# Sums of the attention accumulators moved from TensorE to GpSimd and DMA, with heads laid out as rows before the output projection

**Profiler page.** The page is one execution under the profiler, slowest core; times in us unless marked ns, Lnnn a source line. Parts: engine busy times, 40 slices in busy tenths (PEclk is TensorE's granted clock), DMA queues, the critical chain, the costliest instruction groups (busy, mean ns, idle before and its releaser), DMA issues.

```text
span 224.3 us, 3804 instructions; the slowest of 8 cores (221.4 to 224.3 us)
## 1 busy us (share of the span) xinstructions
PE 202.9 (90%) x1274; PEld 69.7 (31%) x1274; DVE 179.3 (80%) x244; ACT 163.1 (73%) x337; POOL 53.1 (24%) x137
## 2 busy tenths in 40 slices
PE   7595979998799999999999999999999999978774
PEld 7443643354122233223223222322232233212123
DVE  3669789979899989998998999899989989920103
ACT  3145453325889888897988898888979888988960
POOL 1567130364511111221111111112211111111000
PEclk9859699999999999999999999999999999999996
DMA  5931538930030312214030000000000000000001
GB/s 139 189 109 41 158 96 255 279 99 0 7 95 19 101 54 54 76 35 106 1 109 1 1 6 0 1 3 1 1 4 3 0 1 3 1 0 4 1 0 47
DMA packets 14073, 11.77 MB, mean 52 GB/s; under 512 B 2342, under 2 KB 13830, under 8 KB 14054
## 3 DMA queue, kind: packets, MB, share of 16 engines
q1 hardware_dynamic: 13030, 11.42, 19.1%
q0 software_dynamic: 1024, 0.11, 0.4%
HBM read 7.02 MB, written 4.19 MB: 50 GB/s over the span
## 4 chain that ended last, share of the span: by engine, by line
PE 75%; DVE 7%; ACT 7%; DMA 4%; issue 4%; SPq 1%; ACTq 0%; DVEq 0%
PE psO L893 28%; PE psE L875 22%; PE psM L801 12%; DMA x<-in_x 4%; PE psE L823 3%; ACT probs L701 3%; PE psE L845 3%; DVE pmax L544 3%; DVE xn L466 2%; PE psO L852 1%; PE psM L744 1%; ACT x L690 1%; PE psO L845 1%; PE psE L753 1%; DVE rest L475 1%
## 5 line engine op out<-in xcount | busy, mean ns | idle before, releaser
L544 DVE TENSOR_REDUCE pmax<-psM 128x1 f32<-128x1024 f32 x128 | 150.5, 1218 | 10.9 <-PE psM L801 9.9
L701 ACT ACTIVATE probs<-psE 128x512 f32<-128x512 f32 x244 | 127.4, 603 | 14.0 <-PE psE L875 11.5
L893 PE MATMUL psO<-probs,v_aug 128*30 128x512 f32 x512 | 68.1, 603 | 6.3 <-ACT probs L701 3.5
L875 PE MATMUL psE<-qM,kM 51*128 51x512 bf16 x244 | 71.6, 382 | 1.7 <-ACT probs L701 0.5
L801 PE MATMUL psM<-kM,qM 48*128 48x512 bf16 x256 | 62.3, 383 | 2.2 <-DVE pmax L544 2.2
L875 PEld LDWEIGHTS psE<-qM,kM 51*128 51x128 bf16 x244 | 17.8, 94 | 64.3 <-ACT probs L701 56.0
L419 POOL DMA_DIRECT2D qM<-m_rows x32 | 18.0, 564 | 58.9 <-ACT m_rows L680 57.0
L801 PEld LDWEIGHTS psM<-kM,qM 48*128 48x128 bf16 x256 | 14.3, 93 | 24.7 <-DVE pmax L544 17.6
L893 PEld LDWEIGHTS psO<-probs,v_aug 128*30 128x30 f32 x512 | 10.1, 106 | 23.4 <-issue 13.5
L402 POOL CAST m_parts<-rowmax 128x4 bf16<-128x4 f32 x16 | 3.0, 186 | 58.5 <-DVE rowmax L550 58.5
L665 ACT ACTIVATE hs<-psE,w_ffn 128x512 f32<-128x512 f32 x6 | 4.0, 686 | 8.2 <-PE psE L845 5.5
(11 more groups left out here) (109 smaller groups left out, 155.4 us busy)
## 6 DMA issues: line engine op xcount, KB each, us to landing
kM<-k_slots SPq DMA_DIRECT2D x32, 96.0 KB, 2.7
qM<-q_slots SPq DMA_DIRECT2D x16, 96.0 KB, 2.7
k_slots<-parts SPq DMA_DIRECT2D x4, 336.0 KB, 3.5
x<-in_x SPq DMA_DIRECT2D x4, 256.0 KB, 6.3
k_slots<-parts SPq DMA_DIRECT2D x4, 224.0 KB, 3.4
w_ffn<-in_w_ffn SPq DMA_DIRECT2D x1, 834.0 KB, 12.2
qM<-m_rows POOLq DMA_DIRECT2D x32, 3.0 KB, 1.7
k_slots<-parts SPq DMA_DIRECT2D x4, 112.0 KB, 3.8
```

Of the source, the lines that this page charges most:

```text
L544: dve.tensor_reduce(pmax[:, h % 2, qt, c:c + 1], psM[:, slot_of["max", m], :, :], AX.XY, ALU.max).then_inc(m_done, 1)
L701: act.activation(probs[:, n % NPB, :], ring(("scores", n)), ACT.Exp).then_inc(exp_done, 1)
L875: pe.matmul(ring(("scores", n)), kM[rows, h, s * P:(s + 1) * P], qM[rows, h, :], start=True, stop=True).then_inc(scores_ready, 1)
L893: mm = pe.matmul(psO[32 * g:32 * g + VROWS, :], v_aug[:, key_tile(s, n % 2), h // 2, w0:w0 + VROWS], probs[:, n % NPB, :], start=first, st ...
```

**Old kernel.**

| | before |
|---|---|
| time, median of 3 | 226.44 us |
| profiled execution, its own time | 226.11 us |
| its span, the slowest core (all: 221.4 to 224.3) | 224.3 us |
| PE busy | 202.9 us (90%), 1274 matmuls |
| DVE busy | 179.3 us (80%) |
| ACT busy | 163.1 us (73%) |
| Pool busy | 53.1 us (24%) |
| chain that ended last | PE 75%, DVE 7%, ACT 7% |

**Computes.**

```python
x = L0_attn_query                       # [2, 2048, 128]
xn = _layernorm(x)
# attention, 16 heads of 8
q = _split_heads(xn @ q_w.T + q_b, h) / math.sqrt(dh)
k = _split_heads(xn @ k_w.T + k_b, h)
v = _split_heads(xn @ v_w.T + v_b, h)
attn = softmax(einsum('bhqd,bhkd->bhqk', q, k))
ctx = einsum('bhqk,bhkd->bhqd', attn, v).transpose(0, 2, 1, 3).reshape(b, s, d)
attn_out = ctx @ out_w.T + out_b
# FFN: 8 low-rank experts over one base, the best two of a softmax gate
x = x + attn_out + ffn(xn)
```

**Modification.** The matmuls of `pair_sums` go. For each pair but the last, Pool moves two of the four partial sums to the partitions of the others and adds the four in three additions. DMAs that SyncE issues lay the 8 dims of each head as rows of `num`, and the head's denominator, repeated 8 times, as rows of `den`. DVE divides and adds the bias once for 14 heads. PE projects them before the last `products`. The last pair is summed by one matmul for each half of the queries, with weights that also carry its bias, and is projected into the same banks. Two accumulators are used in turn in place of eight, so ACT's `save` waits for Pool's sums of two pairs before. One load of weights (`w_end`) is new, and Pool no longer builds `sel`.

```diff
             def save(p):
                 act.wait_ge(pv_done, (p + 1) * 2 * (KT // PG))
-                act.copy(acc[p], psO[:]).then_inc(acc_saved, 1)
+                if p >= 2:
+                    act.wait_ge(sums_ready, p - 1)
+                act.copy(acc[p % 2], psO[:]).then_inc(acc_saved, 1)
...
-            def pair_sums(p, dst, js):
-                for j in range(GT)[js]:
-                    mm = pe.matmul(dst[:, j, :], acc[p][:, j * P:(j + 1) * P], sel[:], start=True, stop=True)
-                mm.then_inc(summed, 1)
...
+            def sum_groups(p):                                   # Pool
+                of = lambda t, g: t[32 * g:32 * g + VROWS, :]
+                src, out = acc[p % 2], sums[p % 2]
+                pool.wait_ge(acc_saved, p + 1)
+                if p >= 1:
+                    pool.wait_ge(sums_ready, p)
+                pool.tensor_copy(of(moved[0], 0), of(src, 1)).then_inc(moved_done, 1)
+                pool.tensor_copy(of(moved[1], 2), of(src, 3)).then_inc(moved_done, 1)
+                pool.wait_ge(moved_done, 2 * p + 2)
+                pool.tensor_tensor(of(moved[0], 0), of(src, 0), of(moved[0], 0), ALU.add).then_inc(sums_step, 1)
+                pool.tensor_tensor(of(moved[1], 0), of(src, 2), of(moved[1], 2), ALU.add).then_inc(sums_step, 1)
+                pool.wait_ge(sums_step, 2 * p + 2)
+                if p >= 2:
+                    pool.wait_ge(heads_placed[p % 2], 16 * 3 * (p // 2))
+                pool.tensor_tensor(out[:], of(moved[0], 0), of(moved[1], 0), ALU.add).then_inc(sums_ready, 1)
...
             for h in range(2, H):
                 cut(h)
                 send_rows(h)
+                if h % 2 and h >= 3:
+                    sum_groups((h - 3) // 2)
...
+            def place_heads(p):                                  # SyncE
+                sp.wait_ge(sums_ready, p + 1)
+                done = heads_placed[p % 2]
+                for e in range(2):
+                    r, c = 2 * DH * p + DH * e, V0 + VW * e
+                    sp.dma_start(num[r:r + DH, :], sums[p % 2][c:c + DH, :]).then_inc(done, 16)
+                ones = sums[p % 2][V0 + DH:VROWS:VW, :].unsqueeze(1).broadcast_to([2, DH, TQ])
+                sp.dma_start(den[2 * DH * p:2 * DH * (p + 1), :], ones).then_inc(done, 16)
...
-                    if sums_at(t) is not None:                   # PE, in two steps of every second head
-                        p, i = sums_at(t)
-                        take_bank(("sums", (p, i)))
-                        pe.wait_ge(acc_saved, p + 1)
-                        pair_sums(p, sums_of(ring(("sums", (p, i))), slice(0, GT)), tiles[i])
...
+            dve.reciprocal(den[0:AD, :], den[0:AD, :]).then_inc(den_ready, 1)
+            dve.tensor_tensor(ctxA[0:AD, :], num[0:AD, :], den[0:AD, :], ALU.mult).then_inc(ctxA_step, 1)
+            dve.tensor_scalar(ctxA[0:AD, :], ctxA[0:AD, :], vb[0:AD], None, ALU.add).then_inc(ctxA_ready, 1)
+            for i in range(2):
+                dve.wait_ge(last_summed, i + 1)
+                dve.reciprocal(rB[:, queries[i]], psE[32:BROWS, i, queries[i]]).then_inc(rB_ready, 1)
+                dve.tensor_tensor(ctxB[:, queries[i]], psE[0:2 * DH, i, queries[i]], rB[:, queries[i]], ALU.mult).then_inc(ctxB_ready, 1)
...
+            pe.wait_ge(ctxA_ready, 1)                            # PE, the end
+            for i in range(2):
+                for j in range(GT)[tiles[i]]:
+                    pe.matmul(out_bank[i][:, j, :], ctxA[0:AD, j * P:(j + 1) * P], out_w[0:AD], start=(j == tiles[i].start),
+                              stop=False, skip_group_check=True)
             products(NSTEP // 2 - 1)
             for i in range(2):
                 pe.wait_ge(last_saved, i + 1)
-                pair_sums(PAIRS - 1, last_sums[i], tiles[i])
+                pe.matmul(psE[0:BROWS, i, queries[i]], sums_w, acc[(PAIRS - 1) % 2][:, queries[i]], start=True,
+                          stop=True).then_inc(last_summed, 1)
             for i in range(2):
+                pe.wait_ge(ctxB_ready, i + 1)
                 for j in range(GT)[tiles[i]]:
-                    mm = pe.transpose(ctx_bank[i][:, j, :], ctx_tok[:, j, :], ident[:])
-                    mm = pe.matmul(out_bank[i][:, j, :], ctxT[:, j, :], out_w, start=True, stop=True)
+                    mm = pe.matmul(out_bank[i][:, j, :], ctxB[:, j * P:(j + 1) * P], end_w[0:2 * DH], start=False,
+                                   stop=True, skip_group_check=True)
                 mm.then_inc(projected, 1)
```

More of the change, by code:

```diff
@@ L72 @@
 Y_STEP = 1
-SUMS_AT = (5, 7)
 TAIL = NSTEP - STEPS - LEAD + 2
-FILL = 0
+AD = D - 2 * DH
+BROWS = 32 + 2 * DH
 PV_LAG = 2
@@ L92 @@
     "w_ffn": (("wi", F), ("lora_B", F), ("wo", FC * D), ("bi", FC), ("out_w", D)),
+    "w_end": (("sums_w", BROWS), ("end_w", D)),
     "w_rows": (("gate_b", E), ("bo", D), ("out_b", D)),
@@ L115, in due_at @@
     return t >= PV_LAG + 1 and (t - PV_LAG) % 2 == 1
-def sums_at(t):
-    h, s = divmod(t, STEPS)
-    return (h // 2 - 1, SUMS_AT.index(s)) if h and h % 2 == 0 and s in SUMS_AT else None
 def ring_order():
@@ L127, in ring_order @@
     for t in range(NSTEP):
-        order.append((t, ("scores", 2 * t)))
-        if sums_at(t) is not None:
-            order.append((t, ("sums", sums_at(t))))
-        order.append((t, ("scores", 2 * t + 1)))
+        order += [(t, 2 * t), (t, 2 * t + 1)]
     used, bank_of, after = {b: -1 for b in range(NEB)}, {}, {}
-    for k, (t, entry) in enumerate(order):
+    for k, (t, n) in enumerate(order):
         if t == TAIL:
@@ L137, in ring_order @@
         b = min(used, key=lambda c: (used[c], c))
-        bank_of[entry], after[entry] = b, order[used[b]][1] if used[b] >= 0 else None
+        bank_of[n], after[n] = b, order[used[b]][1] if used[b] >= 0 else None
         used[b] = k
@@ L164, in program @@
         wi, lora_b, bi, out_w = (weight(n) for n in ("wi", "lora_B", "bi", "out_w"))
+        sums_w, end_w = (weight(n) for n in ("sums_w", "end_w"))
         wo = weight("wo").rearrange("p (f d) -> p f d", f=FC)
         gate_row, bo_row, ob_row = (weight(n) for n in ("gate_b", "bo", "out_b"))
-        sel, sel2 = sb("sel", [P, PW]), sb("sel2", [P, 2, PW])
         wqs, qbs = sb("wqs", [P, D]), sb("qbs", [P, 1])
@@ L195, in program @@
         probs = sb("probs", [P, NPB, TQ])
-        acc = [x[:, i * GT:(i + 1) * GT, :].rearrange("p k d -> p (k d)") for i in range(NG)] + [rest[:, i, :] for i in range(NG)]
-        ctx_sum, rden = sb("ctx_sum", [P, GT, H * VW]), sb("rden", [P, GT, H])
-        ctx_tok, ctxT, out_tok = (xn[:, i * GT:(i + 1) * GT, :] for i in range(3))
+        quads = [x[:, i * GT:(i + 1) * GT, :].rearrange("p k d -> p (k d)") for i in range(NG)]
+        acc, moved = quads[2:], quads[:2]
+        sums = [sb(f"sums{i}", [VROWS, TQ]) for i in range(2)]
+        num, den, ctxA = rest[:, 0, :], rest[:, 1, :], rest[:, 2, :]
+        ctxB, rB = rest[0:2 * DH, 3, :], rest[0:2 * DH, 4, :]
+        out_tok = xn[:, 2 * GT:3 * GT, :]
         psM, psE, psO = ps("psM", [P, 2, 2, G]), ps("psE", [P, NEB, G]), ps("psO", [P, TQ])
@@ L219, in program @@
             sem(n) for n in ("m_ready", "m_done", "rowmax_ready", "cut_step", "cut_ready"))
-        visited, summed, sums_read, m_rows_ready = sem("visited"), sem("summed"), sem("sums_read"), sem("m_rows_ready")
+        visited, m_rows_ready = sem("visited"), sem("m_rows_ready")
+        moved_done, sums_step, sums_ready = sem("moved_done"), sem("sums_step"), sem("sums_ready")
+        heads_placed = [sem(f"heads_placed{i}") for i in range(2)]
         rows_loaded = [sem(f"rows_loaded{i}") for i in range(2)]
         scores_ready, exp_done, pv_done, acc_saved = sem("scores_ready"), sem("exp_done"), sem("pv_done"), sem("acc_saved")
-        rden_ready, ctx_ready, ctx_turned, projected, out_ready, out_stored = (
-            sem(n) for n in ("rden_ready", "ctx_ready", "ctx_turned", "projected", "out_ready", "out_stored"))
-        last_saved, ctx_copied = sem("last_saved"), [sem(f"ctx_copied{i}") for i in range(2)]
+        den_ready, ctxA_step, ctxA_ready = sem("den_ready"), sem("ctxA_step"), sem("ctxA_ready")
+        last_saved, last_summed, rB_ready, ctxB_ready = (sem(n) for n in ("last_saved", "last_summed", "rB_ready", "ctxB_ready"))
+        projected, out_ready, out_stored = sem("projected"), sem("out_ready"), sem("out_stored")
         fill_turns, step_turns = turns()
@@ L243, in program @@
         queries = [slice(i * TQ // 2, (i + 1) * TQ // 2) for i in range(2)]
-        ctx_bank, out_bank = ([b.rearrange("p (j d) -> p j d", j=GT) for b in banks]
-                              for banks in ([psM[:, 1, i, :] for i in range(2)], [psE[:, 1 + i, :] for i in range(2)]))
+        out_bank = [psM[:, 0, i, :].rearrange("p (j d) -> p j d", j=GT) for i in range(2)]
         EXPERTS = [("base", 1), ("fill", "am0"), ("fill", "am1"), ("low_rank", 0), ("low_rank", 1), ("base", 2), ("low_rank", 2),
@@ L251, in program, with ring @@
```

(99 more changed lines are left out.)

**Forecast.** PE, rarely idle between the maxima's first and last step, was taken as the bound, with DVE nearly full. 226.4 less 7.7 (pair sums), plus 1.0 (Pool stall), less 0.4 (end) gave 219.3 us, between 217.9 and 222.0.

**Outcome.** Run time stayed within half a per cent, down by 0.45%.

| | before | after |
|---|---|---|
| time, median of 20 runs each | 226.93 us | 226.15 us |
| ratio after / before, 95% interval | | 0.9955 [0.9933, 0.9977] |
| profiled execution, its own time | 226.11 us | 227.14 us |
| span of its slowest core (all cores) | 224.3 us (221.4 to 224.3) | 225.3 us (221.5 to 225.3) |
| start of the first maximum to start of the last, all cores | 163.7 to 163.9 us | 157.1 to 158.4 us |

A forecast was written before the change was run, and what follows sets the result against it.

The forecast's parts named there:

- the sum for the end of the kernel: At the end: projection of 14 heads adds 0.5 us, turn, bias copies and divisions give 0.9 us less; net 0.4 us less.
- A group of pair sums is worth 0.55 us on the path, 14 groups 7.7 us: On PE: twelve groups beside the maxima give 6.6 us, the two after them 1.1 us, together 7.7 us.
- DVE can take the faster pace, but hardly more: Among the maxima: two-step period 2.39 us, where two maxima alone would ask some 2.36 us of DVE.
- Pool's sums delay the next cut of a row maximum into bf16 parts, and cost 1.0 us: On Pool, among the maxima: at most 6.3 us per pair; stall at worst 0.5 us, six times; 1.0 us taken.
- The strongest way to slower: Pool's 44 us of new work and DVE block each other, six cuts some 3 us late: 236 us; chance of slower 0.05.
- have two heads of time: The DMAs, said to move little, have two heads of time; no cost was put on them.
- Eight such passes took 1.50 us; PE has about 0.7 us idle there, so 0.5 us is added: At the end, before the last products: projecting 14 heads adds eight passes on PE, 0.5 us more.
- The turn and the copies with bias go, wider divisions come: 0.9 us less: At the end: removing the turn and bias copies, with wider divisions coming in, leaves 0.9 us less.

**Why the prediction was wrong.**

The prediction was 219.3 us, in a range of 217.9 to 222.0; measured were 226.15 us. The direction was right and the size was not: faster by 1.0 us (ratio 0.9955 [0.9933, 0.9977]), where 7.1 us were forecast. What failed is the sum for the end of the kernel, which was put at 0.4 us less. The main cause is that DVE's reciprocals in the new tail (from the end of the last exponential to the last addition) cost 3.35 us for 112x512 and 1.75 us for each 16x256, in series with PE. With both turned into copies of the same shapes, and nothing else (the result is then no longer divided), the tail was 5.64 us in place of 13.87 and the kernel took 217.99 us.

- **A group of pair sums is worth 0.55 us on the path, 14 groups 7.7 us: right.** The two-step period went from 2.94 to 2.39 us where the sums had been. From the first maximum to the last exponential the cores show 6.4 to 7.8 us less, of which 1.1 us behind the last maximum, as was said. On the three cores whose PE didn't wait for the DMA of the keys at the start, the maxima took 6.6 us less, which is twelve times 0.55.
- **DVE can take the faster pace, but hardly more: right.** It was busy 38.99 of 40 us after, 37.29 before.
- **Pool's sums delay the next cut of a row maximum into bf16 parts, and cost 1.0 us: a small miss.** The whole took 5.3 us (119.95 to 125.26) and not up to 6.3, since a copy is 0.60 us and not 1.27. The cut ended at 126.2 us, 0.9 us before PE came to turn these parts (`visit`). No wait of a visit for Pool is in the profile. Nor did Pool and DVE hold each other up: the maxima stayed at 1219 ns. The strongest way to slower, 236 us, rested on that and didn't come about.
- **The DMAs that place the heads "have two heads of time": wrong for the seventh pair.** They landed at 206.6 us, 2.6 us before the last exponential ended. This alone cost nothing: with the reciprocals as copies the DMA landed as late, and the context was ready before the last exponential ended. It left a slow reciprocal no room.
- **"Eight such passes took 1.50 us; PE has about 0.7 us idle there, so 0.5 us is added": wrong.** The passes were priced, and what they wait for was not. The context of the 14 heads was taken as ready. It was ready at 211.2 us, 2.1 us after the last exponential, by a chain of DMA landing (206.6), reciprocal (3.35), multiplication (0.69) and bias (0.49), and the passes stand ahead of the last products in PE's order. The last products started 4.1 us late. The duration of 1.50 us had been read where the granted clock was 0.71 (220.0 to 221.6 us of the kernel before). With the reciprocals as copies the same passes took 1.16 us and put the last products off by 0.4 us, near the 0.5 that were forecast. With the passes moved behind the last products and sums, and nothing left out, the tail was 5.9 us shorter and the kernel took 221.02 us.
- **"The turn and the copies with bias go, wider divisions come: 0.9 us less": wrong in the term of the divisions.** The prediction gave them no duration of their own. A reciprocal of 16x256 takes 1.75 us, and there are two in the chain. With these two alone as copies of 0.42 us, which is what a final addition of 128x256 takes, the tail was 3.2 us shorter and the kernel took 223.15 us. The page of before held a warning:

```profile
L561 DVE RECIPROCAL rden<-ctx_sum 128x14 f32<-128x14 f32 x4 | 0.5, 198 | 9.8 <-ACT ctx_sum L685 9.8
L561 DVE RECIPROCAL rden<-psM 128x2 f32<-128x2 f32 x2 | 0.2, 158 | 9.8 <-PE psM L823 9.8
```

Twelve more columns took 40 ns more, which gives 3.3 ns a column, against 1.6 ns a column for the additions (0.42 us for 256). For 512 columns that is an estimate of 1.9 us, still not much over half of the measured 3.35.
- **Not in the prediction: PE's clock.** PE was idle for 2.7 us ahead of the projection, the granted clock fell to 0.50 (1.2 GHz), and the projection and the last products took 2.08 and 1.93 us in place of 1.16 and 1.06. With PE kept busy through the wait by matmuls that nothing reads, the clock stayed at 1.00 (2.4 GHz), the tail was 2.2 us shorter and the kernel took 224.14 us. This share exists only because of the wait: with the reciprocals as copies and nothing added, the clock was 1.00 and the two took 1.16 and 1.06 us.

Put together, 6.4 to 7.8 us were saved ahead of the tail, and the tail took about 7.7 us more where 0.4 us less had been forecast; the 1.0 us of stall on Pool didn't come. The net of the two profiles is near nothing. The 1.0 us of the repeated runs is no more than the spread of the tails before (5.45 to 6.61 us) and of the stretch of the maxima after (157.1 to 158.4 us), so the traces don't show in which stretch it was won.

The Trainium skill (VectorE: DVE Perf Modes, "First, the fixed hardware budget") says that Reciprocal runs as an iterative divide with a repeat count of 8. If that meant eight cycles a column at the 0.96 GHz of the same page (Specifications), 512 columns would take an estimated 4.3 us (512 times 8 by 0.96). The trace has 3.35 us, so this reading gives a slow operation but not its duration; the measured 6.3 ns a column is what counts. Of the clock, the Trainium skill (TensorE: Matmul & The Clock Gate, "What's actually happening") says that activity releases a throttle that is otherwise on; the rows agree, with 0.50 behind 2.7 us of idle time and 1.00 where PE was kept busy.

Not tried: a kernel in which the reciprocals are taken of fewer columns, or of each pair as it arrives. Whether DVE, at 39 of 40 us, could have taken them among the maxima is open.

**What to carry to other kernels.**

When work is moved off the bound engine into a tail, write out the whole chain by which the moved work becomes ready, with the duration of each operation in its new shape, and compare its end with the moment at which the first engine in order needs it; a wait in front of an in-order queue delays all that stands behind it, needed or not. The cost of a reciprocal went by its columns here and not by the number of its values: 112x512 took 3.35 us and 16x256 1.75 us, 1.9 times as long for twice the columns and 14 times the values. Turning heads into rows made DVE's division of 14 heads 512 columns long, where it had been four of 14 columns. If a late operand only adds to a sum that is complete at the very end, put its matmuls behind those that are ready: here that order alone brought the kernel to 221.02 us.

**What was not expected of the hardware.**

- DVE's reciprocal in f32: 3.353 us for 112x512 from SBUF, 1.748 us for 16x256 from PSUM, about 6.3 ns for each added column (1.605 us over 256 columns; the two read from different memories). Copies of the same shapes took 0.43 and 0.42 us.
- Pool's addition takes the same time on 30 partitions (1.26 us for 512 columns) as on 128 (1.27 us), and its copy from one group of 32 partitions to another takes 0.60 us.
- Pool's busy time between 80 and 120 us rose from 6.81 to 18.58 us beside a DVE busy for 39 of 40 us, and DVE's reductions out of PSUM didn't become slower.
